# Residual sum on TensorE, bank copy and last norm on ScalarE, final sum on VectorE

## The edit

Before, `d_un` is the normalised row of u, and `d_t` and `d_root` carry the gate's factor `d_scale` (with u = `d_scale` times `d_v`, up to the mean). Now the whole row is kept in units of `d_v`: `d_un` is `d_v * d_rinv` plus a shift that holds 1/`d_scale` (`d_inv`), the mean and the bias are folded into new weights `w1_c`, and the relu needs no bias. `d_scale` comes back only in the last norm's factor `d_ry` and in the variance of y. TensorE adds `d_v` into `D_O` through the identity ahead of `d_down`'s products. ScalarE copies the bank to `d_y` (`d_sums`) and applies the last norm (`d_last_norm`), each in two halves. VectorE has four more small operations of 128x8 a tick and one addition of 128x1024 (`d_sum`) in place of `d_residual` and `d_result`. The pieces in which the table is zeroed are half as large and twice as many.

```diff
-    ZERO_PIECE = 2048
+    ZERO_PIECE = 1024
+    PIECES = 4
...
-        d_v = fsb("d_v", [P, 2, PAIRS * D * 2])
-        d_prod = fsb("d_prod", [P, 2, PAIRS * D * 2])
-        d_un = fsb("d_un", [P, 2, TD, D])
+        d_v = fsb("d_v", [P, U, PAIRS * D * 2])
+        d_prod = fsb("d_prod", [P, PAIRS * D * 2])
+        d_un = fsb("d_un", [P, TD, D])
...
+        def half_by_node(tile, e):
+            return by_node(tile)[:, e * PAIRS // 2:(e + 1) * PAIRS // 2]
...
+                dve.memset(n_mean[:], -1.0 / D)
+                dve.tensor_scalar(b_mean[:], b_col[:, 0:1].to_broadcast([P, P]), 1.0 / D, None, ALU.mult)
...
+                dve.tensor_tensor(w1_c[:], bank[:, 2, 0:F], w1_g[:], ALU.add)
...
-                    after(dve, d_un_done, a.done(2))
-                    dve.tensor_tensor(by_pair(d_v[:, s]), by_pair(d_x[:, k]), stat_of_pairs(d_xbn[:, s], 1), ALU.max).then_inc(d_v_done, 1)
+                    after(dve, d_o_done[1], a.done(U))
+                    dve.tensor_tensor(by_pair(d_v[:, k]), by_pair(d_x[:, k]), stat_of_pairs(d_xbn[:, s], 1), ALU.max).then_inc(d_v_done, 1)
...
                 def d_gates(a):
 
-                    s = a.slot(2)
+                    s, k = a.slot(2), a.slot(U)
                     dve.wait_ge(d_ex_done, a.done())
                     dve.tensor_scalar(d_exp1[:, s], d_ex[:, s], 1.0, None, ALU.add).then_inc(d_exp1_done, 1)
                     dve.wait_ge(d_exp1_done, a.done())
                     dve.reciprocal(d_beta[:, s], d_exp1[:, s]).then_inc(d_beta_done, 1)
                     dve.wait_ge(d_beta_done, a.done())
-                    dve.tensor_tensor(d_scale[:, s], d_beta[:, s], d_rstd[:, s], ALU.mult).then_inc(d_scale_done, 1)
+                    dve.tensor_tensor(d_scale[:, k], d_beta[:, s], d_rstd[:, s], ALU.mult).then_inc(d_scale_done, 1)
+                    dve.tensor_tensor(d_inv[:, s], d_exp1[:, s], d_rootx[:, s], ALU.mult).then_inc(d_inv_done, 1)
                     dve.wait_ge(d_scale_done, a.done())
-                    dve.tensor_tensor(d_scale2[:, s], d_scale[:, s], d_scale[:, s], ALU.mult).then_inc(d_scale2_done, 1)
+                    dve.tensor_tensor(d_scale2[:, k], d_scale[:, k], d_scale[:, k], ALU.mult).then_inc(d_scale2_done, 1)
                     dve.wait_ge(d_scale2_done, a.done())
                     dve.wait_ge(d_vbn_done, a.done())
-                    dve.tensor_tensor(d_uvar[:, s], d_scale2[:, s], stat(d_vbn[:, s], 2), ALU.mult).then_inc(d_uvar_done, 1)
+                    dve.tensor_tensor(d_uvar[:, s], d_scale2[:, k], stat(d_vbn[:, s], 2), ALU.mult).then_inc(d_uvar_done, 1)
 
                 def d_shift(a):
 
                     s = a.slot(2)
                     dve.wait_ge(d_rinv_done, a.done())
-                    dve.tensor_tensor(d_t[:, s], d_scale[:, s], d_rinv[:, s], ALU.mult).then_inc(d_t_done, 1)
-                    dve.wait_ge(d_t_done, a.done())
-                    dve.scalar_tensor_tensor(d_nmt[:, s], stat(d_vbn[:, s], 1), -1.0, d_t[:, s], ALU.mult, ALU.mult).then_inc(d_nmt_done, 1)
-
-                def d_residual(e):
-                    def step(a):
-
-                        s = a.slot(2)
-                        dve.wait_ge(d_o_done[e], a.done())
-                        after(dve, d_out_done, a.done(2))
-                        for j in range(e * T, (e + 1) * T):
-                            last = dve.scalar_tensor_tensor(node(d_y[:, s], j), d_un[:, s, j], d_root[:, a.slot(U), j:j + 1],
-                                                            tiles(D_O)[:, j - e * T], ALU.mult, ALU.add)
-                        last.then_inc(d_y_done[e], 1)
-                    return step
+                    dve.tensor_tensor(d_mr[:, s], stat(d_vbn[:, s], 1), d_rinv[:, s], ALU.mult).then_inc(d_mr_done, 1)
+                    dve.wait_ge(d_mr_done, a.done())
+                    dve.wait_ge(d_inv_done, a.done())
+                    dve.tensor_tensor(d_shift_u[:, s], d_inv[:, s], d_mr[:, s], ALU.subtract).then_inc(d_shift_u_done, 1)
 
                 def d_stats_of_y(a):
 
                         last = dve.bn_stats(d_ybn[:, s, q * 6:(q + 1) * 6], d_y[:, s, q * 2 * D:(q + 1) * 2 * D])
                     last.then_inc(d_ybn_done, 1)
 
-                def d_result(a):
-
-                    s, k = a.slot(2), a.slot(U)
+                def d_spread_of_y(a):
+
+                    s = a.slot(2)
+                    dve.wait_ge(d_ybn_done, a.done())
+                    dve.tensor_tensor(d_yvar[:, s], d_scale2[:, a.slot(U)], stat(d_ybn[:, s], 2), ALU.mult).then_inc(d_yvar_done, 1)
+
+                def d_shift_of_y(a):
+
+                    s = a.slot(2)
                     dve.wait_ge(d_rstdy_done, a.done())
+                    after(dve, d_yn_done, a.done(2))
+                    dve.tensor_tensor(d_ry[:, s], d_scale[:, a.slot(U)], d_rstdy[:, s], ALU.mult).then_inc(d_ry_done, 1)
+                    dve.wait_ge(d_ry_done, a.done())
+                    dve.scalar_tensor_tensor(d_shift_y[:, s], stat(d_ybn[:, s], 1), -1.0, d_ry[:, s], ALU.mult, ALU.mult)\
+                       .then_inc(d_shift_y_done, 1)
+
+                def d_sum(a):
+
+                    k = a.slot(U)
+                    dve.wait_ge(d_yn_done, a.done())
                     dve.wait_ge(d_xc_done, a.done())
-                    after(dve, d_stored[k], a.landed(U))
-                    for j in range(TD):
-                        last = dve.scalar_tensor_tensor(d_out[:, k, j], node(d_y[:, s], j), d_rstdy[:, a.slot(U), j:j + 1],
-                                                        d_xc[:, k, j * D:(j + 1) * D], ALU.mult, ALU.add)
-                    last.then_inc(d_out_done, 1)
-
-                walk(dve, GROUPS, [(EACH, 5, d_result), (SPARSE, 9, f_sums), (SPARSE, 8, f_divisors), (SPARSE, 7, f_flags),
-                                   (EACH, 1, d_dots), (SPARSE, 7, f_maxima), (SPARSE, 6, f_products), (EACH, 3, d_residual(0)),
-                                   (EACH, 1, d_gates), (EACH, 0, d_stats), (EACH, 3, d_residual(1)), (EACH, 1, d_shift),
-                                   (SPARSE, 7, f_denominators), (SPARSE, 4, f_shift), (EACH, 0, d_clipped), (EACH, 3, d_stats_of_y),
+                    dve.tensor_tensor(d_out[:, k], d_out[:, k], d_xc[:, k].rearrange("p (j d) -> p j d", j=TD), ALU.add)\
+                        .then_inc(d_out_done, 1)
+
+                walk(dve, GROUPS, [(EACH, 5, d_sum), (SPARSE, 9, f_sums), (SPARSE, 8, f_divisors), (SPARSE, 7, f_flags),
+                                   (EACH, 1, d_dots), (EACH, 4, d_shift_of_y), (SPARSE, 7, f_maxima), (SPARSE, 6, f_products),
+                                   (EACH, 1, d_gates), (EACH, 0, d_stats), (EACH, 1, d_shift), (SPARSE, 7, f_denominators),
+                                   (SPARSE, 4, f_shift), (EACH, 0, d_clipped), (EACH, 3, d_stats_of_y), (EACH, 3, d_spread_of_y),
                                    (SPARSE, 3, f_stats)], (1, 5, 2 * T), ROUND)
...
+                    act.activation(d_rootx[:, s], d_lnx[:, s], ACT.Exp, scale=0.5)
...
-                    act.activation(d_root[:, a.slot(U)], d_ln[:, s], ACT.Exp, scale=0.5)
                     act.activation(d_rinv[:, s], d_ln[:, s], ACT.Exp, scale=-0.5).then_inc(d_rinv_done, 1)
 
                 def d_normed(a):
 
                     s = a.slot(2)
-                    act.wait_ge(d_nmt_done, a.done())
-                    after(act, d_y_done[1], a.done(2))
+                    act.wait_ge(d_shift_u_done, a.done())
+                    after(act, d_tr_done[1], a.done(1))
                     for j in range(TD):
-                        last = act.activation(d_un[:, s, j], node(d_v[:, s], j), ACT.Identity, bias=d_nmt[:, s, j:j + 1],
-                                              scale=d_t[:, s, j:j + 1])
+                        last = act.activation(d_un[:, j], node(d_v[:, a.slot(U)], j), ACT.Identity, bias=d_shift_u[:, s, j:j + 1],
+                                              scale=d_rinv[:, s, j:j + 1])
                     last.then_inc(d_un_done, 1)
 
                 def d_transposed(e):
                         act.wait_ge(d_z_done[e], a.done())
                         after(act, d_o_done[e], a.done(1))
                         for h in range(H2):
-                            last = act.activation(d_rz[:, e * H2 + h], bank[:, D_Z + h], ACT.Relu, bias=z_bias[:, h:h + 1])
+                            last = act.activation(d_rz[:, e * H2 + h], bank[:, D_Z + h], ACT.Relu)
                         last.then_inc(d_rz_done[e], 1)
                     return step
 
+                def d_sums(e):
+                    def step(a):
+
+                        s = a.slot(2)
+                        act.wait_ge(d_o_done[e], a.done())
+                        after(act, d_yn_done, a.done(2))
+                        act.activation(half_by_node(d_y[:, s], e), bank[:, D_O].rearrange("p (q t d) -> p q t d", q=PAIRS // 2, t=2), ACT.Copy)\
+                           .then_inc(d_y_done[e], 1)
```

(69 more changed lines are left out.)

## The computation

```
h = max(layernorm(x), 0)
# layer 0, per node (he = attention sum over the node's incoming edges, 0 where it has none)
beta = sigmoid([he, h, he - h] @ W_beta)
u    = beta * h + (1 - beta) * he
z    = relu((layernorm(u) * g + b) @ W_ff1) @ W_ff2
x1   = x + layernorm(z + u)
# layer 1: out = x1 + ssp(agg @ w_o1 + b_o1) @ w_o2 + b_o2, agg summed over the edges
```

## Baseline

| | before |
|---|---|
| time, median of 3 | 4018.09 us |
| the profiled execution's own time | 4024.72 us |
| its span | 4022.9 us |
| TensorE (PE) busy | 2822.4 us, 70% |
| VectorE (DVE) busy | 2913.5 us, 72% |
| ScalarE (ACT) busy | 2000.7 us, 50% |
| GpSimd (POOL) busy | 2138.4 us, 53% |

### One profiled run, no edit

The page is one execution under the profiler, slowest core; times in us unless marked ns, Lnnn a source line. Parts: engine busy times, 40 slices in busy tenths (PEclk is TensorE's granted clock), DMA queues, the critical chain, the costliest instruction groups (busy, mean ns, idle before and its releaser), DMA issues. The chain is left out here.

```text
span 4022.9 us, 50869 instructions
## 1 busy us (share of the span) xinstructions
PE 2822.4 (70%) x11374; PEld 1908.1 (47%) x11374; DVE 2913.5 (72%) x9378; ACT 2000.7 (50%) x5100; POOL 2138.4 (53%) x1733
## 2 busy tenths in 40 slices
PE   5777777777776777777756888888888885444343
PEld 3444444444444444444424766666777664222221
DVE  6999998899988989899957788777777772111111
ACT  4655655565555555555625555555555552222221
POOL 5444434344433434343403666666666666888887
PEclk8888887888878888788866666666666665555555
DMA  6522222222222222222212333233333322333333
GB/s 232 201 97 85 84 83 78 82 90 82 84 75 82 87 72 82 89 82 79 70 57 56 62 68 61 60 60 60 60 60 60 60 37 19 31 31 31 31 31 29
DMA packets 232537, 289.46 MB, mean 72 GB/s; under 512 B 119233, under 2 KB 145656, under 8 KB 229158
## 3 DMA queue, kind: packets, MB, share of 16 engines
q1 hardware_dynamic: 147078, 198.64, 16.1%
q0 software_dynamic: 81536, 62.76, 11.1%
q10 hardware_dynamic: 3744, 26.36, 1.7%
HBM read 153.61 MB, written 135.74 MB: 72 GB/s over the span
## 5 line engine op out<-in xcount | busy, mean ns | idle before, releaser
L453 POOL DMA_INDIRECT room<-in_x_dram,room x392 | 412.5, 1052 | 415.2 <-issue 281.0
L553 POOL TENSOR_TENSOR room<-room,wb_row 128x1024 f32<-128x1024 f32 x98 | 195.0, 1990 | 757.4 <-DVE room L683 757.4
L961 PE MATMUL bank<-w_c,room 128*128 128x128 f32 x3136 | 525.8, 338 | 80.9 <-DVE room L732 80.9
L961 PEld LDWEIGHTS bank<-w_c,room 128*128 128x128 f32 x3136 | 506.8, 253 | 91.3 <-issue 91.3
L948 PE MATMUL bank<-room,w_g 128*128 128x512 f32 x784 | 455.0, 709 | 65.3 <-ACT room L858 64.5
L866 ACT ACTIVATE room<-bank,z_bias 128x512 f32<-128x512 f32 x392 | 246.2, 679 | 420.4 <-PE bank L948 420.4
L936 PE MATMUL bank<-ident,room 128*128 128x128 f32 x784 | 156.6, 333 | 328.3 <-ACT room L850 328.3
L1131 POOL DMA_INDIRECT agg<-room x196 | 311.6, 1590 | 67.1 <-issue 58.9
L1519 PE MATMUL bank<-room 128*128 128x64 f32 (+1 forms) x1568 | 344.4, 392 | 0.0
L1153 POOL DMA_INDIRECT out_dram<-room x196 | 307.6, 1569 | 66.6 <-issue 58.9
L936 PEld LDWEIGHTS bank<-ident,room 128*128 128x128 f32 x784 | 104.2, 166 | 476.3 <-ACT room L850 389.0
(11 more groups left out here) (193 smaller groups left out, 6618.1 us busy)
## 6 DMA issues: line engine op xcount, KB each, us to landing
room<-in_x_pairs_dram SPq DMA_DIRECT2D x98, 512.0 KB, 4.1
out_dram<-room SPq DMA_DIRECT2D x98, 512.0 KB, 2.9
agg<-zeros ACTq DMA_DIRECT2D x25, 1024.0 KB
room<-in_dst_row_dram SPq DMA_DIRECT2D x49, 256.5 KB
room<-in_attrT_dram SPq DMA_DIRECT2D x49, 256.0 KB
xd_dram<-room SPq DMA_DIRECT2D x49, 256.0 KB, 3.1
q_dram<-room SPq DMA_DIRECT2D x49, 256.0 KB, 3.5
room<-q_dram SPq DMA_DIRECT2D x49, 256.0 KB
```

The costliest lines, as they stand in the source:

```text
L453: pool.indirect_dma_start(to, None, dram, bass.IndirectOffsetOnAxis(ap=index, axis=0), bounds_check=last_row, oob_is_err=False).then_inc(s ...
L961: last = pe.matmul(tiles(D_O)[:, j], d_rz[:, e * H2 + h, j * P:(j + 1) * P], w2_c[:, h], start=(h == 0), stop=(h == H2 - 1))
```

## A guess before measuring

VectorE was taken to bound the first stage, with a ScalarE-TensorE loop close behind. Ticks falling from 20.8 to 20.2 us give 98 x 0.6 = 59 us less, cut to 50 for VectorE slowing beside GpSimd: 3968 us, range 3880 to 4070.

## Timing with the edit

The kernel now needs 2.5% more time.

The kernel after took 4122.12 us (median of 4 runs, 4117.33 to 4124.62) against 4019.65 us before: a ratio of 1.0253, with a 95% interval of 1.0222 to 1.0284. The forecast was 3968 us. The profiled execution took 4123.64 us.

What follows compares the result with a forecast made beforehand.

Steps and rivals of the forecast that it cites:

- That VectorE sets the pace and no longer binds afterwards: First stage: VectorE, busy 449 of 500 us, was taken to set the pace before the change and not after it.
- the 3.3 us of the forecast (18.7 to 15.4): VectorE's busy time per first-stage tick: last norm and residual leave, smaller operations come back, 18.7 to about 15.4 us.
- The four new small operations, put at 0.7 us in all: VectorE, each tick: four small operations given back beside a 128x1024 one of 1.2 us, estimated at 0.7 us in all.
- the loop of TensorE and ScalarE, which the forecast had put close behind: First stage: a loop between ScalarE (282 of 500 us busy) and TensorE (364), taken as close behind VectorE.
- About 20.1 us for the kind of tick with ScalarE's gap, 20 to 20.7 us for the kind in which ScalarE is filled: Tick times after the change, from following both orders of steps: with ScalarE idling before a relu, and without; 20.2 us on average.
- the mean of 20.8 us that the forecast compared with: First-stage tick before the change, both kinds together: some 2050 us over 98 ticks, 20.8 us each.
- The identity products, forecast at 1.15 us each: TensorE, each tick: two added 512-column products, 1.15 us each at the stretch's mixed clock, taking TensorE from 15.2 to 17.5 us.
- The strongest other way: Rival: a longer ScalarE and TensorE loop and a later bank copy make the kernel slower, 4096 us; chance of slower 0.22.
- its price of 0.8 us a tick: The slower case's added time per first-stage tick, 78 us in all on top of 4018 us.

## Afterwards

### Why the prediction was wrong

**The main cause.** The change took work off the busiest engine and put part of it into a loop of two engines that was about as long as that engine's list. In every second tick, in which ScalarE also normalises rows of the edges (the sparse norm), it did half of the last norm (1.66 us) ahead of the bank copy for which TensorE's next products wait. With only that half moved behind the copy, and every instruction kept on its engine, the kernel took 4046.82 us instead of 4122.12 us (ratios to before 1.0083 and 1.0253): two thirds to three quarters of the loss. With the whole norm on VectorE it took 4040.95 us (1.005). What is left after the move lies in the first ten ticks: in the profiled executions they took 198.0 us, against 177.2 us before, while the 87 behind them took no longer than before (1811 against 1818 us).

**That VectorE sets the pace and no longer binds afterwards: half right, and worth little.** VectorE's busy share of the stretch from 1000 to 1500 us fell from 90% to 77%, so it no longer binds. But its relief was 1.8 us a tick (18.5 to 16.7), not the 3.3 us of the forecast (18.7 to 15.4). The four new small operations, put at 0.7 us in all, take 1.9 us: three take 0.17 us each and the variance of y 1.45 us on average, nearly always until a GpSimd addition of 128x1024 that runs beside it ends. This term was mis-sized, but VectorE had room for it. But VectorE was not ahead of the others: the loop of TensorE and ScalarE, which the forecast had put close behind, was as long. Even with half the norm moved to its better place, the 87 ticks behind the first ten took 1811 us, against 1818 us before and 1882 us after; with the whole norm on VectorE, which is then 92% busy, they took 1819 us. With the full sum computed, no run here got more than those 7 us out of VectorE's relief.

**About 20.1 us for the kind of tick with ScalarE's gap, 20 to 20.7 us for the kind in which ScalarE is filled: the step that failed.** The first kind, without the sparse norm, came out at 20.2 us on average, as forecast, and 0.8 us under its 21.0 us of before (ticks 17 to 88, without the longer one in each round of eight). The kind with the sparse norm came out at 22.3 us; before it had 19.3 us, less than the mean of 20.8 us that the forecast compared with. So one kind won what was promised and the other lost nearly four times as much. The forecast had followed both lists with one set of durations, with 1.15 us for an identity product, near the 1.07 us of the full clock. In the trace the tick with the sparse norm begins behind 4.3 us in which TensorE waits for the dense norm (ScalarE's normalised rows of u), and the matmuls then run slowly: the identity product takes 1.92 us and the down products (those with `w2_c`, into the same bank) 2.89 us, against 1.07 and 1.95 us in the other kind of tick. The identity product's factor of nearly two is that between the clock's levels, 1.2 and 2.4 GHz; the granted clock of the stretch was 0.84. This slow start was already in the trace of before (a wait of 4.49 us, then 3.62 us for the down products), and the identity product made it only 0.5 us longer. New is what follows: half the norm makes TensorE wait 2.89 us a second time, and the pair behind it is slow again (2.05 and 2.70 us). Before, TensorE waited 2.40 us at this place, for VectorE, and the down products behind took 2.02 us. With the half moved, the wait was 1.34 us and the pair took 1.15 and 1.95 us. So 1.66 us of ScalarE work in a bad place cost 1.5 us of waiting and 1.65 us of clock, some of which other waits absorb; the tick shrank by 2.0 us when it was moved (21.97 to 19.96 us), with the granted clock of the stretch up from 0.84 to 0.88. The Trainium skill, TensorE: Matmul & The Clock Gate, Part 1, says that the throttled state is the default and that activity releases it; the trace after agrees, with slow matmuls behind each of the two waits.

**The identity products, forecast at 1.15 us each: too small, and not what they cost in the end.** Measured they take 66.0 us / 45 products = 1.47 us each in that stretch (one product is two entries), because nearly half of them fall into slow time, where one takes 1.9 to 2.05 us; at the full clock it is 1.07 us. Taking them out (the residual is then missing from the sum) gave 64 us, 4057.62 us (1.0084), not the 2.9 us per two ticks that their place in the chain promises (over 120 us): of the 1.92 us at the slow start of a tick only 0.5 us came back, because the down products and the up products (those with `w1_c`) behind them then took 3.62 and 2.40 us instead of 2.89 and 1.88 us.

**The two losses don't add up.** With the products out and the norm on VectorE, the kernel took 4067.44 us (1.0117), no better than with either edit alone. VectorE was busy 90% of the time again, and the granted clock was 0.83; with the norm on VectorE and the products kept VectorE was busy 92% and the clock 0.89. So "64 us for the products and 81 us for the norm" must not be read as shares of the loss.

**The slow start, not in the prediction at all.** The first ten ticks took 212.2 us, before 177.2 us. The change also made four small pieces of zeroing a tick out of two large ones, and ScalarE issues them: four in a row held it for 2.9 to 4.6 us, the two of before for 0.8 to 1.1 us. With the old pieces the first ten ticks took 199.0 us and the kernel 4111.0 us (1.0186 to 1.0259 of before, which overlaps with the change's own 1.0222 to 1.0284). Moving half the norm had about the same effect on them (198.0 us). The prediction says nothing of this part of the diff. No run had both edits, so how much of the 35 us the two explain together stays open.

**The strongest other way, as it was told:** "ScalarE's longer list and the identity products stand in series in the loop, and the bank now waits for a copy behind the last norm's first half", which gave 4096 us. That is what happened, with 4122 us. The mechanism was seen, and its price of 0.8 us a tick, for which the prediction shows no working, was near: the 87 ticks behind the first ten lost 64 us, 0.74 us each. The 26 us that are missing lie in the slow start: the first ten ticks lost 35 us, of which this price covers 8. It was taken for the less likely case although ScalarE's work in the tick with the sparse norm had been counted as full.

**What else was ruled out.** The wait that stands out on VectorE (5 us in every second tick, for the roots that ScalarE takes late, with the attention's maxima behind it) is no cause: with the two steps swapped the kernel took 4125.74 us (1.0254). With the swap and without the identity products it took 4051.46 us (1.0063), near the 4057.62 us (1.0084) without the products alone. The buffer of `d_un`, cut from two to one, had no run of its own, but the dense norm that writes it had no idle time before it between 200 and 2000 us.

### What to carry to other kernels

When a step moves from the busiest engine to one with idle time, ask not whether the idle time is long enough but what stands right behind the new step in that engine's fixed order, and who waits for that; a step that fits into a later wait should be put there. Follow each kind of tick with the durations of its own rows: a longer wait of TensorE can also make the matmuls behind it slow. Here 1.5 us more of waiting came with 1.65 us of slower products, while before the change, in the tick looked at, the products behind a wait of 2.40 us at the same place ran fast. Do not add up what single edits give back when they share a loop, and look at the small parts of a diff whose engine has just lost its slack.

### What the runs showed of the hardware

Less work on TensorE did not make a faster kernel, and probably a slower one: with the norm on VectorE, taking out TensorE's identity products (about 48 per 500 us) went with a granted clock of 0.83 instead of 0.89, and 4067.44 us instead of 4040.95 us. The former scatters over 40 us, and the ratios to before, 1.0117 (1.007 to 1.0165) and 1.005 (1.0032 to 1.0067), nearly meet. In the stretch from 200 to 2000 us the same down products took 453.5 us (336 ns an entry) without them and 377.9 us (295 ns) with them. That the clock made the difference is argued from these rows; no run kept the clock up by other means.

A small VectorE operation took as long as the GpSimd operation beside it. The 128x8 product for the variance of y took 0.17 us when no GpSimd addition ran and up to 1.88 us when it started during GpSimd's addition of 128x1024; 80 of 83 times between 200 and 2000 us it ended within 0.04 us of that addition's end. With half the norm moved, which shifts the two against each other, it took 0.17 us in 44 of 87 cases and 0.63 us on average. What this costs the kernel was not measured.

Of ScalarE's DMA issues in a row the later ones are dearer than the first. In one of the first ticks after, the four issues took 0.33, 0.47, 1.27 and 1.19 us:

```profile
29.30 0.33 ACTq L793 DMA_DIRECT2D agg<-zeros  x1
...
29.66 0.47 ACTq L793 DMA_DIRECT2D agg<-zeros  x1
...
30.16 1.27 ACTq L793 DMA_DIRECT2D agg<-zeros  x1
...
31.45 1.19 ACTq L793 DMA_DIRECT2D agg<-zeros  x1
```

What stays open: one tick in eight, where the loop's rounds meet, is longer than the others, 28.3 us on average before and 23.6 us after (ticks 17 to 88). The change made these shorter, which hides part of its loss in the others; some waits of 3 us there are put down to "issue", which is nothing that the profile shows, and no run was made on it.
